# Attention kernel on one core: the query's cast at the head of ScalarE's step, its low part between two score copies

## The chip, the core and the metric

The kernel runs on one core of one Trainium2 chip, as one launch. A core has five engines that run side by side, each taking its own instructions in order: TensorE (matmuls), VectorE, ScalarE, GpSimd (POOL in the profile) and SyncE (SP), which here issues every DMA. They wait for one another on semaphores, and the kernel writes every wait by hand. The metric is the device time of the whole launch in microseconds (us). The kernel before took 2142.41 us, the median of 3 runs (2138.76 to 2143.4).

## The reference

The input x has 2 images of 512 channels and 64 x 64 = 4096 pixels, in float32. What is computed per image, cut to what matters:

```python
x0 = x
x = group_norm(x)                                # 32 groups
g = mean(softmax(x over pixels) * x)             # one value per channel
kv_in = concat([g broadcast, x])                 # 1024 channels
q = proj(proj(x));  k = proj(proj(kv_in));  v = proj(kv_in)   # to 256 channels, relu(w@x * gain + bias)
sim  = einsum('bcn,bcm->bnm', q, k) * 256 ** -0.5             # 4096 x 4096
attn = softmax(sim, axis=-1)
ctx  = einsum('bnm,bcm->bcn', attn, v)
out  = x0 + proj(ctx)                            # back to 512 channels
```

## The kernel before

An image has a projection part (queries stored to DRAM, keys and values kept on chip) and an attention part, which takes most of the time. Attention goes by tiles of 128 queries: 32 tiles an image, four to a block of 512 pixels. Products that need more precision than one matmul gives are made of two parts, a high part (a cast) and a low part (the value less the high part), and three matmuls. Each query tile is therefore loaded as `q_raw`, cast to `q_hi` by ScalarE (`q_high`, line 616) and reduced to `q_lo` by VectorE (`q_low`, line 1128); the buffers have two slots, for even and odd tiles.

The work is staggered over tiles. In step t (a step is called `i` within its block, 0 to 3):

- TensorE (`step`, line 872) computes the scores of tile t+1 in eight banks of 512 keys, turns the context of tile t-1, and multiplies the probabilities of tile t with the values, in four chunks of 1024 keys. It needs `q_lo` of tile t+1 at the start and `pt_lo` of tile t chunk by chunk.
- VectorE (`step`, line 1133) copies the eight score banks of tile t+1 (`copy_scores`), takes the row maximum (`row_max`), computes `ct_lo` of tile t-1, transposes the four chunks of tile t+1 within 32 x 32 blocks (`turn`), takes the inverse of the row sum, and computes `q_lo` of tile t+2. In the middle of the copies `finish_context` closes tile t-1.
- ScalarE (`step`, line 656) casts `ct_hi` of tile t-1, computes the four exponentials of tile t+1, casts `q_hi` of tile t+2, and then casts the four transposed chunks of tile t+1 (`pt_high`, to `pt_hi`), each as soon as its load has landed.
- GpSimd computes `pt_lo` of tile t+1 chunk by chunk (`pt_low`).
- SyncE stores the transposed chunks to a DRAM scratch and loads them back in the order that finishes the transposition (`turn_tile`, line 424). The load buffer `pt_raw` has two halves, so chunk 3 is loaded when `pt_lo` of chunk 1 is done (line 416). At the head of its step SyncE loads the query tile t+2 (`load_q`), behind the loads of the step before. In image 0 the second and the third step of a block also load pieces of the next image ahead of the query, and the fourth step loads parts of x for the output.

The first step of a block other than the first is `step_project`: it also projects the finished block, adds x and stores the output. There `turn_tile` issues the output stores between and behind the loads (`outs`).

The order on each engine is the order in which the code is written; no scheduler moves anything. `q_high` waits for its load and for the scores of the tile that used the slot before; `q_low` waits for the cast of the same tile, `dve.wait_ge(q_hi_done, t + 1)`. An image has 30 steps with a `q_high` and a `q_low`; the first two query tiles of an image are cast ahead of them (lines 609 and 610).

Of the kernel before, what the change touches and what calls it, by code (L numbers as in the profile page):

```python
# [32 lines left out]
TPB = BLK // P  # L33
NT = HW // P
NJ = HW // BLK
# [30 lines left out]
def build(nc, x, w_proj, w_glob, w_out, affine, v_affine, ident_in, group_in, out):  # L66
    with ExitStack() as ctx:
# [144 lines left out]
        def key_cols(j):  # L212
            return slice(j * BLK, (j + 1) * BLK)
# [326 lines left out]
        def _(act):  # L540
# [75 lines left out]
            def q_high(slot, pair, scored):  # L616
                act.wait_ge(q_in[slot], pair * 16 + 16)
                act.wait_ge(scores_ready, START + scored)
                nc.scalar.copy(q_hi[:, slot], q_raw[:, slot]).then_inc(q_hi_done, 1)

            def exponential(t, parity, c):
                if c == 0:
                    act.wait_ge(max_ready, START + t + 1)
                    act.wait_ge(inv_ready, START + t - 1)
                nc.scalar.activation(probs[:, c + 1], probs[:, c + 1], ACT.Exp,  # L625
                                     bias=neg_max[:, parity:parity + 1],
                                     accum_out=row_sums[:, parity, c:c + 1]).then_inc(probs_ready, 1)

            def pt_high(t, c):
                act.wait_ge(pt_in[c], t * (16 * NQ) + 16 * NQ)  # L630
                act.wait_ge(pv_done, START + t * NCH - NCH + c + 1)
                nc.scalar.copy(pt_hi[:, c].rearrange("p m (a j) -> p m a j", a=NQ),  # L632
                               pt_raw[:, c % 2].rearrange("p a m j -> p m a j")).then_inc(pt_hi_done, 1)

            def ctx_part_out(t, parity):
                act.wait_ge(pv_done, START + t * NCH + NCH)
                act.wait_ge(inv_ready, START + t + 1)
                act.wait_ge(ctx_ready, START + t)
                nc.scalar.activation(ctx_part[:], ps[:, CTX_BANK + parity, TC:2 * TC], ACT.Copy,
                                     scale=row_inv[:, parity:parity + 1]).then_inc(part_ready, 1)  # L640

            def ct_high(t, y0, i):
                act.wait_ge(ct_ready, START + t + 1)
                if i == 0:
                    act.wait_ge(o_ready, START + y0)
                nc.scalar.copy(ct_hi[:, :, i * P:(i + 1) * P], ps[:, CT_BANK, 0:TC].rearrange("p (o n) -> p o n", o=NO))\  # L646
                    .then_inc(ct_hi_done, 1)

            def project_out(g, co):
                act.wait_ge(o_ready, START + g * NC + co + 1)  # L650
                act.wait_ge(y_stored[(co + 2) % NC], START + g * 16 + (16 if co >= 2 else 0))
                nc.scalar.activation(y_out[:, co % 2], ps[:, O_BANK - co % 2], ACT.Relu,  # L652
                                     bias=aff[:, OB + co:OB + co + 1], scale=aff[:, OG + co:OG + co + 1])\
                    .then_inc(o_relu, 1)

            def step(b, blk, i, last=False, first=False):

                g = b * NBLK + blk
                t = g * TPB + i
                if not first:  # L660
                    ct_high(t - 1, g * NC, i - 1)
                for c in range(NCH):
                    exponential(t + 1, (i + 1) % 2, c)
                if not last or i < TPB - 2:
                    q_high(i % 2, g * (TPB // 2) + i // 2 + 1, t * NJ + NJ)
                pt_high(t + 1, 0)
                ctx_part_out(t, i % 2)
                for c in range(1, NCH):
                    pt_high(t + 1, c)

            def step_project(b, blk):

                g = b * NBLK + blk
                t = g * TPB
                ct_high(t - 1, (g - 1) * NC, TPB - 1)
                for c in range(NCH):
                    exponential(t + 1, 1, c)
                q_high(0, g * (TPB // 2) + 1, t * NJ + NJ)
                project_out(g - 1, 0)
                project_out(g - 1, 1)  # L680
                pt_high(t + 1, 0)
                pt_high(t + 1, 1)
                ctx_part_out(t, 0)
                project_out(g - 1, 2)
                pt_high(t + 1, 2)
                project_out(g - 1, 3)
                pt_high(t + 1, 3)
# [17 lines left out]
            def image(b, more_images):  # L705
# [42 lines left out]
                for i in range(1, TPB - 1):  # L748
                    step(b, NBLK - 1, i, True)
# [223 lines left out]
        def _(dve):  # L973
# [104 lines left out]
            def copy_scores(t, j):  # L1078

                if j % 2 == 0 and j // 2 + 1 < NCH:  # L1080
                    dve.wait_ge(turn_stored[j // 2 + 1], START + t * 16)
                if j == 0:
                    dve.wait_ge(max_ready, START + t)
                if j == 6:
                    dve.wait_ge(turned, START + t * NCH)
                dve.wait_ge(scores_ready, START + t * NJ + j + 1)
                nc.vector.tensor_scalar(score_cols(j), ps[:, S_BANK + j % RING_S], SCALE, None, ALU.mult,  # L1087
                                        ALU.max, accum_out=blk_max[:, j:j + 1]).then_inc(scores_copied, 1)

            def turn(t):  # L1090

                for c in range(NCH):
                    dve.wait_ge(probs_ready, START + t * NCH + c + 1)
                    if c == 0:
                        dve.wait_ge(turn_stored[0], START + t * 16)
                    else:
                        dve.wait_ge(turned, START + t * NCH + c)
                    nc.vector.transpose(probs[:, c].rearrange("p (r m j) -> p r m j", r=NQ, m=KT),  # L1098
                                        probs[:, c + 1].rearrange("p (m r j) -> p r m j", r=NQ, m=KT))\
                        .then_inc(turned, 1)  # L1100

            def row_max(t, parity):
                dve.wait_ge(scores_copied, START + t * NJ + NJ)
                nc.vector.tensor_reduce(neg_max[:, parity:parity + 1], blk_max[:], AX.X, ALU.max, negate=True)\  # L1104
                    .then_inc(max_ready, 1)
# [9 lines left out]
            def finish_context(t, parity):  # L1115
                dve.wait_ge(part_ready, START + t + 1)
                dve.wait_ge(ct_ready, START + t)
                nc.vector.scalar_tensor_tensor(out=ctx_row[:], in0=ps[:, CTX_BANK + parity, 0:TC],
                                               scalar=row_inv[:, parity:parity + 1], in1=ctx_part[:],
                                               op0=ALU.mult, op1=ALU.add).then_inc(ctx_ready, 1)  # L1120

            def ct_low(t, i):
                dve.wait_ge(ct_hi_done, t + 1)
                nc.vector.tensor_tensor(ct_lo[:, :, i * P:(i + 1) * P],  # L1124
                                        ps[:, CT_BANK, 0:TC].rearrange("p (o n) -> p o n", o=NO),
                                        ct_hi[:, :, i * P:(i + 1) * P].bitcast(F32), ALU.subtract).then_inc(ct_split, 1)

            def q_low(t, slot):
                dve.wait_ge(q_hi_done, t + 1)
                nc.vector.tensor_tensor(q_lo[:, slot], q_raw[:, slot], q_hi[:, slot].bitcast(F32), ALU.subtract)\  # L1130
                    .then_inc(q_split, 1)

            def step(b, blk, i, more_images, first=False, last=False):

                t = (b * NBLK + blk) * TPB + i
                parity = (i + 1) % 2
                for j in range(NJ):
                    copy_scores(t + 1, j)
                    if not first and j == 3:
                        finish_context(t - 1, (i - 1) % 2)  # L1140
                row_max(t + 1, parity)
                if not first:
                    ct_low(t - 1, (i - 1) % TPB)
                turn(t + 1)
                row_inverse(t + 1, parity)
                if not last or i < TPB - 2:
                    q_low(t + 2, i % 2)
                if more_images and i in (1, 2):
                    piece_stats(b, blk, 2 * i - 2)
                    piece_stats(b, blk, 2 * i - 1)  # L1150
# [148 lines left out]
            for n in range(NBLK):  # L1299
                dve.wait_ge(img_ready, n + 1)  # L1300
                for c in range(NC):
                    last = nc.vector.bn_stats(bn_part[:, c, n], x_img[:, c, key_cols(n)])  # L1302
# [58 lines left out]
```

## Time and profile before

The profile is that of one execution, which took 2142.15 us; the span from its first to its last instruction is 2140.4 us, and the mean granted clock of TensorE is 0.978 of its full speed.

| engine | busy us | share of the span | instructions |
|---|---|---|---|
| TensorE (PE) | 1941.5 | 91% | 9656 |
| VectorE (DVE) | 1178.9 | 55% | 2244 |
| ScalarE (ACT) | 876.4 | 41% | 1282 |
| GpSimd (POOL) | 892.4 | 42% | 516 |

DMA moves 366.98 MB. Busy shares are averages over the whole launch; an engine that is rarely busy can still be the one that others wait for, if its work stands in a row of dependent steps. Who is waited for is read from the rows below: a time line gives for each instruction its start, its duration and, where the engine stood idle before it, the idle time with the instruction that ended it.

### The profile page before, as it was taken

To read this page: it belongs to the slowest core of one execution; us is meant where nothing else is said; L and a number is where in the kernel's file an instruction comes from. 1 tells how busy PE (TensorE), PEld (TensorE's weight loads), DVE (VectorE), ACT (ScalarE), POOL (GpSimd) and SP (SyncE) were. 2 spreads that over 40 slices of the span, in tenths; PEclk is the share of its full clock that TensorE was granted. 3 is DMA by queue.
4 is the path that set the end of the run, shared out by engine and by line. 5 is a ranking of instruction groups with operands and counts; after the bars stand their busy time and mean duration, and the time that the engine had idled before them with its cause. 6 is when DMAs were issued, how large, how long until landed. Compare 5 with 4: busy or idle time off the path is not lost.

```text
span 2140.4 us, 31328 instructions
## 1 busy us (share of the span) xinstructions
PE 1941.5 (91%) x9656; PEld 1625.7 (76%) x9656; DVE 1178.9 (55%) x2244; ACT 876.4 (41%) x1282; POOL 892.4 (42%) x516
## 2 busy tenths in 40 slices
PE   0689989999999999999978999899999999999996
PEld 0568877887887878887857788778787888778784
DVE  5995655454555555555549766444544544454541
ACT  0563333434443444344447432334444444444342
POOL 0245423444443444443443452434344444434344
PEclk9989999999999999999979999999999999999998
DMA  6012246666666767676773222566676676667664
GB/s 223 20 69 69 73 120 201 201 200 195 203 205 212 211 197 209 194 211 184 224 234 122 89 69 84 170 186 192 184 208 198 195 201 192 190 197 206 193 192 137
DMA packets 358314, 366.98 MB, mean 171 GB/s; under 512 B 25600, under 2 KB 324864, under 8 KB 358272
## 3 DMA queue, kind: packets, MB, share of 16 engines
q1 hardware_dynamic: 358272, 366.46, 57.3%
q8 instruction: 21, 0.34, 0.1%
q14 instruction: 21, 0.17, 0.0%
HBM read 206.97 MB, written 159.38 MB: 171 GB/s over the span
## 4 chain that ended last, share of the span: by engine, by line
issue 42%; POOL 26%; PE 13%; DMA 5%; DVE 4%; ACT 4%; SPq 4%; POOLq 1%; ACTq 0%; DVEq 0%
POOL pt_lo L288 22%; PE ps L768 12%; DMA pt_raw<-probs_scratch 5%; SPq L420 3%; POOL y_out L246 2%; ACT probs L625 2%; DVE probs L1098 1%; POOL h_lo L263 1%; DVE bn_part L1302 1%; DVE max_part L1296 1%; ACT pt_hi L632 1%; POOL w_lo L282 1%; SPq L355 1%; ACT y_out L652 0%; DVE x_blk L978 0%
## 5 line engine op out<-in xcount | busy, mean ns | idle before, releaser
L288 POOL TENSOR_TENSOR pt_lo<-pt_raw,pt_hi 128x1024 fp32r<-128x1024 f32 x256 | 613.7, 2397 | 881.0 <-ACT pt_hi L632 880.9
L835 PE MATMUL ps<-v_hl,pt_hi 128*128 128x512 f32 x2048 | 737.8, 403 | 28.0 <-POOL pt_lo L288 27.8
L632 ACT CAST pt_hi<-pt_raw 128x1024 fp32r<-128x1024 f32 x256 | 268.7, 1050 | 930.1 <-DMA pt_raw<-probs_scratch 930.1
L1087 DVE TENSOR_SCALAR_CACHE_REDUCE probs<-ps 128x512 f32<-128x512 f32 x512 | 353.3, 691 | 414.4 <-PE ps L768 406.7
L836 PE MATMUL ps<-v_hl,pt_lo 128*128 128x256 f32 x2048 | 577.1, 282 | 0.0
L835 PEld LDWEIGHTS ps<-v_hl,pt_hi 128*128 128x128 f32 x2048 | 387.4, 189 | 124.5 <-issue 20.4
L768 PE MATMUL ps<-k_hi,q_hi 128*128 128x512 f32 x1024 | 406.9, 397 | 51.9 <-DVE q_lo L1130 44.9
L768 PE MATMUL ps<-k_hi,q_lo 128*128 128x512 f32 x1024 | 402.9, 393 | 0.0
L768 PE MATMUL ps<-k_lo,q_hi 128*128 128x512 f32 x1024 | 402.8, 393 | 0.0
L836 PEld LDWEIGHTS ps<-v_hl,pt_lo 128*128 128x128 f32 x2048 | 389.9, 190 | 0.6
L1098 DVE STREAM_TRANSPOSE probs<-probs 128x1024 f32<-128x1024 f32 x256 | 318.9, 1246 | 83.7 <-ACT probs L625 63.5
L625 ACT ACTIVATE probs<-probs,neg_max 128x1024 f32<-128x1024 f32 x256 | 291.3, 1143 | 20.2 <-DVE neg_max L1104 20.2
L768 PEld LDWEIGHTS ps<-k_hi,q_hi 128*128 128x128 f32 x1024 | 194.7, 190 | 102.6 <-issue 55.0
L768 PEld LDWEIGHTS ps<-k_hi,q_lo 128*128 128x128 f32 x1024 | 194.7, 190 | 41.7
L768 PEld LDWEIGHTS ps<-k_lo,q_hi 128*128 128x128 f32 x1024 | 194.9, 190 | 39.4
L1124 DVE TENSOR_TENSOR ct_lo<-ps,ct_hi 128x256 fp32r<-128x256 f32 x64 | 27.2, 425 | 285.6 <-ACT ct_hi L646 285.6
L263 POOL TENSOR_TENSOR h_lo<-lin,h_hi 128x512 fp32r<-128x512 f32 x60 | 81.8, 1380 | 125.2 <-DVE h_hi L998 92.7
L246 POOL TENSOR_TENSOR y_out<-y_out,x_res 128x512 f32<-128x512 f32 x64 | 85.0, 1347 | 67.6 <-ACT y_out L652 62.0
L255 POOL TENSOR_SCALAR x_blk<-x_blk,neg_mean,rstd 128x256 f32<-128x256 f32 x112 | 78.0, 711 | 81.7 <-DMA x_blk<-in_x_dram 81.7
L567 ACT ACTIVATE lin<-ps,aff 128x512 f32<-128x512 f32 x96 | 71.3, 773 | 44.7 <-PE ps L768 44.7
L978 DVE TENSOR_SCALAR x_blk<-x_img,neg_mean,rstd 128x512 f32 (+1 forms) x72 | 77.1, 1130 | 0.4 <-issue 0.2
L768 PE MATMUL ps<-w_hi,x_hi 128*128 128x256 f32 x256 | 72.7, 284 | 0.0
(126 smaller groups left out, 2115.5 us busy)
## 6 DMA issues: line engine op xcount, KB each, us to landing
probs_scratch<-probs SPq DMA_DIRECT2D x256, 512.0 KB, 3.7
pt_raw<-probs_scratch SPq DMA_DIRECT2D x1024, 128.0 KB, 3.5
x_res<-in_x_dram SPq DMA_DIRECT2D x96, 256.0 KB, 3.4
x_img<-in_x_dram SPq DMA_DIRECT2D x16, 1024.0 KB, 11.9
out_dram<-y_out SPq DMA_DIRECT2D x64, 256.0 KB, 2.5
x_blk<-in_x_dram SPq DMA_DIRECT2D x28, 512.0 KB, 3.8
q_scratch<-lin SPq DMA_DIRECT2D x32, 256.0 KB, 2.0
q_raw<-q_scratch SPq DMA_DIRECT2D x64, 128.0 KB, 2.9
```

Source lines behind the costliest of these rows:

```text
L246: nc.gpsimd.tensor_tensor(y_out[:, co % 2], y_out[:, co % 2], x_res[:, co % 2], ALU.add)\
L255: last = nc.gpsimd.tensor_scalar(x_blk[:, c, cols], x_blk[:, c, cols], neg_mean[:, c:c + 1], rstd[:, c:c + 1], ALU.add, ALU.mult)
L263: nc.gpsimd.tensor_tensor(h_lo[:, oc], lin[:, oc], h_hi[:, oc].bitcast(F32), ALU.subtract)\
L288: nc.gpsimd.tensor_tensor(pt_lo[:, c].rearrange("p m (a j) -> p m a j", a=NQ), pt_raw[:, c % 2].rearrange("p a m j -> p m a j"), pt_hi[:, ...
L625: nc.scalar.activation(probs[:, c + 1], probs[:, c + 1], ACT.Exp, bias=neg_max[:, parity:parity + 1], accum_out=row_sums[:, parity, c:c + ...
L632: nc.scalar.copy(pt_hi[:, c].rearrange("p m (a j) -> p m a j", a=NQ), pt_raw[:, c % 2].rearrange("p a m j -> p m a j")).then_inc(pt_hi_don ...
L768: last = nc.tensor.matmul(out_ap, w, m, start=(k == 0), stop=(k == n - 1))
L835: nc.tensor.matmul(bank, pt_hi[:, c, k], v_hl[:, m], start=(m == 0), stop=False)
L836: last = nc.tensor.matmul(bank[:, 0:TC], pt_lo[:, c, k], v_hl[:, m, 0:TC], start=False, stop=(m == NT - 1))
L978: last = nc.vector.tensor_scalar(x_blk[:, c], source(c), neg_mean[:, c:c + 1], rstd[:, c:c + 1], ALU.add, ALU.mult)
L1087: nc.vector.tensor_scalar(score_cols(j), ps[:, S_BANK + j % RING_S], SCALE, None, ALU.mult, ALU.max, accum_out=blk_max[:, j:j + 1]).then_i ...
L1098: nc.vector.transpose(probs[:, c].rearrange("p (r m j) -> p r m j", r=NQ, m=KT), probs[:, c + 1].rearrange("p (m r j) -> p r m j", r=NQ, m ...
```

## The change

ScalarE's cast of the query (`q_high`) moves from behind the four exponentials to the head of the step, ahead of `ct_high`, in the ordinary step and in the step with the projection. VectorE's `q_low` moves from the end of the step to the place behind the sixth score copy. No instruction is added or removed, and the waits that each carries are the same.

```diff
# ScalarE, step
                 t = g * TPB + i
+                if not last or i < TPB - 2:
+                    q_high(i % 2, g * (TPB // 2) + i // 2 + 1, t * NJ + NJ)
                 if not first:
                     ct_high(t - 1, g * NC, i - 1)
                 for c in range(NCH):
                     exponential(t + 1, (i + 1) % 2, c)
-                if not last or i < TPB - 2:
-                    q_high(i % 2, g * (TPB // 2) + i // 2 + 1, t * NJ + NJ)
                 pt_high(t + 1, 0)
# ScalarE, step_project
                 t = g * TPB
+                q_high(0, g * (TPB // 2) + 1, t * NJ + NJ)
                 ct_high(t - 1, (g - 1) * NC, TPB - 1)
                 for c in range(NCH):
                     exponential(t + 1, 1, c)
-                q_high(0, g * (TPB // 2) + 1, t * NJ + NJ)
                 project_out(g - 1, 0)
# VectorE, step
                     if not first and j == 3:
                         finish_context(t - 1, (i - 1) % 2)
+                    if j == 5 and (not last or i < TPB - 2):
+                        q_low(t + 2, i % 2)
                 row_max(t + 1, parity)
                 if not first:
                     ct_low(t - 1, (i - 1) % TPB)
                 turn(t + 1)
                 row_inverse(t + 1, parity)
-                if not last or i < TPB - 2:
-                    q_low(t + 2, i % 2)
```

On ScalarE, at the border of the third and the fourth step of a block (line numbers are those of the kernel before; ISA and REGISTER rows are waits and address arithmetic):

```order
 L632 CAST pt_hi<-pt_raw 128x1024
-L646 CAST ct_hi<-ps 128x2x128
-L623 REGISTER_ALU
-L625 ACTIVATE probs,row_sums<-probs,neg_max 128x1024 x4
-L618 ISA
-L619 CAST q_hi<-q_raw 128x256
+L618 ISA
+L619 CAST q_hi<-q_raw 128x256
+L646 CAST ct_hi<-ps 128x2x128
+L623 REGISTER_ALU
+L625 ACTIVATE probs,row_sums<-probs,neg_max 128x1024 x4
```

The first row is the fourth `pt_hi` of the step before. Behind it stood `ct_hi` and the exponentials, and now stands `q_hi` with its wait.

On VectorE, in the first step of an image, where the rows of one kind stand together (probs,blk_max are the score copies):

```order
-L1087 TENSOR_SCALAR probs,blk_max<-ps 128x512 x8
-L1104 TENSOR_REDUCE neg_max<-blk_max 128x1
-L1098 STREAM_TRANSPOSE probs<-probs 128x1024 x4
-L1110 TENSOR_REDUCE row_sum<-row_sums 128x1
-L1113 RECIPROCAL row_inv<-row_sum 128x1
-L1130 TENSOR_TENSOR q_lo<-q_raw,q_hi 128x256
+L1087 TENSOR_SCALAR probs,blk_max<-ps 128x512 x6
+L1130 TENSOR_TENSOR q_lo<-q_raw,q_hi 128x256
+L1087 TENSOR_SCALAR probs,blk_max<-ps 128x512 x2
+L1104 TENSOR_REDUCE neg_max<-blk_max 128x1
+L1098 STREAM_TRANSPOSE probs<-probs 128x1024 x4
```

`q_lo` was the last row of the step, and now stands ahead of the last two copies, the row maximum and the transpositions. The order on TensorE, GpSimd and SyncE is the same.

## Rows read from the trace of the kernel before

**Rows 1.** Busy time by engine: us, share of the span, instructions.

```profile
PE 1941.5 (91%) x9656; PEld 1625.7 (76%) x9656; DVE 1178.9 (55%) x2244; ACT 876.4 (41%) x1282; POOL 892.4 (42%) x516
```

**Rows 2.** Waits of the whole span: us in total, times, longest us.

```profile
PE ps L768 <- DVE q_lo L1130: 44.9, 29, 1.9
...
ACT q_hi L619 <- DMA q_raw<-q_scratch: 11.0, 7, 2.1
```

**Rows 3.** One block: busy us by engine (instructions), granted clock, DMA share, GB/s.

```profile
1645.89:1744.91 99.02, 96.03 (x481) 80.43 (x480) 48.70 (x104) 41.41 (x65) 43.55 (x21) 1.00 0.67 196
```

**Rows 4.** Time line of ScalarE, image 1: start us, us, instruction [idle before, releaser].

```profile
1670.73 1.05 ACT L632 CAST pt_hi<-pt_raw 128x1024 fp32r<-128x1024 f32 x1 [2.56 <-DMA pt_raw<-probs_scratch]
...
1695.06 1.05 ACT L632 CAST pt_hi<-pt_raw 128x1024 fp32r<-128x1024 f32 x1 [2.71 <-DMA pt_raw<-probs_scratch]
1696.02 0.37 ACT L646 CAST ct_hi<-ps 128x256 fp32r<-128x256 f32 x1
1696.28 1.15 ACT L625 ACTIVATE probs<-probs,neg_max 128x1024 f32<-128x1024 f32 x1
...
1719.40 1.05 ACT L632 CAST pt_hi<-pt_raw 128x1024 fp32r<-128x1024 f32 x1 [2.54 <-DMA pt_raw<-probs_scratch]
...
1720.61 1.16 ACT L625 ACTIVATE probs<-probs,neg_max 128x1024 f32<-128x1024 f32 x1
```

**Rows 5.** Time line of VectorE, the same step of image 1.

```profile
1688.57 0.69 DVE L1087 TENSOR_SCALAR_CACHE_REDUCE probs<-ps 128x512 f32<-128x512 f32 x1 [0.66 <-PE ps L768]
...
1691.30 0.69 DVE L1087 TENSOR_SCALAR_CACHE_REDUCE probs<-ps 128x512 f32<-128x512 f32 x1 [0.67 <-PE ps L768]
...
1692.03 0.16 DVE L1104 TENSOR_REDUCE neg_max<-blk_max 128x1 f32<-128x8 f32 x1
...
1697.55 5.30 DVE L1098 STREAM_TRANSPOSE probs<-probs 128x1024 f32<-128x1024 f32 x4 [0.71 <-ACT probs L625]
...
1703.02 0.43 DVE L1130 TENSOR_TENSOR q_lo<-q_raw,q_hi 128x256 fp32r<-128x256 f32 x1
```

**Rows 6.** Time line of ScalarE, steps with a late query load, both images.

```profile
935.71 1.05 ACT L632 CAST pt_hi<-pt_raw 128x1024 fp32r<-128x1024 f32 x1 [2.31 <-DMA pt_raw<-probs_scratch]
...
942.90 0.41 ACT L619 CAST q_hi<-q_raw 128x256 fp32r<-128x256 f32 x1 [1.32 <-DMA q_raw<-q_scratch]
...
961.49 1.05 ACT L632 CAST pt_hi<-pt_raw 128x1024 fp32r<-128x1024 f32 x1 [2.42 <-DMA pt_raw<-probs_scratch]
...
1974.24 0.39 ACT L619 CAST q_hi<-q_raw 128x256 fp32r<-128x256 f32 x1
```

**Rows 7.** Time line of VectorE at the heads of the two attention parts.

```profile
286.43 0.16 DVE L1104 TENSOR_REDUCE neg_max<-blk_max 128x1 f32<-128x8 f32 x1
...
1336.89 0.69 DVE L1087 TENSOR_SCALAR_CACHE_REDUCE probs<-ps 128x512 f32<-128x512 f32 x1
...
1337.50 0.69 DVE L1087 TENSOR_SCALAR_CACHE_REDUCE probs<-ps 128x512 f32<-128x512 f32 x1
```

**Rows 8.** Time line of ScalarE, an exponential that waits for the row maximum.

```profile
286.62 1.16 ACT L625 ACTIVATE probs<-probs,neg_max 128x1024 f32<-128x1024 f32 x1 [10.09 <-DVE neg_max L1104]
```

**Rows 9.** Time line of SyncE's DMA issues: loads of the query.

```profile
939.86 0.38 SPq L399 DMA_DIRECT2D q_raw<-q_scratch  x1
...
960.34 0.38 SPq L399 DMA_DIRECT2D q_raw<-q_scratch  x1
...
1673.52 0.41 SPq L399 DMA_DIRECT2D q_raw<-q_scratch  x1
...
1971.72 0.41 SPq L399 DMA_DIRECT2D q_raw<-q_scratch  x1
```

**Rows 10.** The tile q_raw: time of its loads from issue to landing.

```profile
DMA to landing us min/median/max: 2.2/2.9/4.8
```

**Rows 11.** Two stretches behind a wait of TensorE, columns as in rows 3.

```profile
344.00:346.00 2.00, 1.83 (x5) 1.52 (x6) 2.00 (x5) 0.00 (x0) 0.00 (x0) 0.64 1.00 292
346.00:348.00 2.00, 2.00 (x6) 1.54 (x6) 1.12 (x3) 0.00 (x0) 0.00 (x0) 0.51 1.05 236
```

## The prediction

> **What bounds the kernel now.** I read four views: the busy times, the table of waits, the stretch of one block, and the time lines of single engines. The busy times make TensorE look like the bound, at 91% of the span [rows 1], and the table of waits shows what the change is about: TensorE waited 29 times for the query's low part, 44.9 us together [rows 2]. Inside one block of four steps TensorE is busy for 96.03 of 99.02 us at a granted clock of 1.00 [rows 3], so it has 3 us of room in a block and no more. Whether those waits are time that can be had depends on what else is late, and the time line of ScalarE answers that.
>
> On ScalarE every step has the same joint [rows 4]. The fourth cast pt_hi starts (1695.06), the cast ct_hi follows 0.96 us later (1696.02), and the first exponential of the next tile starts 1.22 us after the cast (1696.28). One step on it is the same: cast at 1719.40, exponential at 1720.61. The reader is to see that the exponential starts as soon as ScalarE has done the fourth cast, not when its input is there: the row maximum it needs was begun at 1692.03 and took 0.16 us [rows 5], 4 us earlier. Of the 60 steps that the change touches, 58 have the distance of 1.22 us; the other two, the first of each image, have no ct_hi and start 0.95 us after the cast.
>
> So the period is a ring: exponential, transpositions (from 1697.55 [rows 5]), store, load, pt_hi and pt_lo of chunks 0 and 1, load of chunk 3 into the buffer that chunk 1 leaves, the fourth pt_hi, the next exponential. It takes 24.34 us from 1695.06 to 1719.40 [rows 4], and TensorE is not in it. TensorE waits for the low part because it is a little faster than the ring. Shorten that wait and TensorE meets the next thing the ring has not delivered, pt_lo. What counts is therefore what the change does to the stretch between the fourth pt_hi and the first exponential.
>
> **The change part by part.** *ScalarE.* The cast q_hi moves from behind the four exponentials to the joint itself, ahead of ct_hi. At its old place it was covered: after it ScalarE waits several us for the transposed probabilities. At the new place it stands in the ring, 0.41 us [rows 6].
>
> *VectorE.* The subtraction q_lo moves from the end of the step, where it starts at 1703.02, to a place behind the sixth score copy [rows 5]. That copy starts at 1688.57, and the two left would end with a row maximum at 1692.03. But q_lo needs the q_hi of the same step, and in ScalarE's order that q_hi comes behind the fourth pt_hi, 1695.06 + 0.96 = 1696.02 at the earliest. VectorE is in order, so copies seven and eight, the row maximum, ct_lo and the transpositions queue behind a q_lo that waits from about 1689.3 on. For whom? The exponential needs that row maximum, so the four us of room are gone and the exponential waits for a series that begins at the joint.
>
> The series, counted from the start of the fourth pt_hi: 0.96 to q_hi [rows 4]; 0.41 for q_hi [rows 6] and 0.03 to hand over, as from a row maximum that ends at 286.59 to an exponential at 286.62 [rows 7, 8]; 0.43 for q_lo [rows 5]; 0.61 from copy seven to copy eight, the pitch of copies that don't wait, 1336.89 to 1337.50 [rows 7]; 0.73 from copy eight to the row maximum, 1691.30 to 1692.03 [rows 5]; 0.19 from there to the exponential, 286.43 to 286.62 [rows 7, 8]. Sum 3.36 us, against 1.22 before: **2.14 us more in each step.** ct_hi (0.37) lies beside the series, and ct_lo beside the first exponential. The trace has no copy behind a q_lo: overlap of the two may take 0.14 off, longer hand-overs may add as much, so 2.0 to 2.3. The steps with both moved instructions are the 64 casts less the two ahead of each image's first step: 60. **60 x 2.14 = 128 us.**
>
> *SP's queue.* q_hi needs its load, which SP issues behind the loads of the fourth chunk, in some steps also behind output stores or x loads. At its old place that was hidden under the exponentials, but for 7 waits of 11.0 us [rows 2]. At the new place it is not:
> - Second step of a block, image 1, blocks 1 to 7 (7 steps): the load waits for the last two output stores and is issued at 1673.52 [rows 9], when the fourth pt_hi began at 1670.73 [rows 4]. A load of this kind took at most 2.52 us, 1971.72 [rows 9] to a q_hi that started unhindered at 1974.24 [rows 6]. So q_hi starts at 1676.04, not at 1671.69: 4.35 us late (4.0 with the shortest landing, 2.2 [rows 10]). 7 x 4.35 = 30 us.
> - The same 7 steps of image 0 have two x loads in front too. There q_hi is seen waiting: load at 939.86 [rows 9], cast at 942.90, fourth pt_hi at 935.71 [rows 6], so 942.90 - 936.67 = 6.23 us late. Something comes back: in those steps the late load also held up the stores of the transposed chunks, and the ring took 25.78 us from 935.71 to 961.49 [rows 6] against 24.34. With ScalarE held up, SP is done ahead of the stores: 1.44 less. 7 x (6.23 - 1.44) = 34 us.
> - Third and fourth steps of image 0 and fourth steps of image 1 (21 steps) have two x loads ahead: issued at 960.34 [rows 9]; with the 3.04 us of the waiting load above it lands at 963.38, where q_hi could start at 961.49 + 0.96 = 962.45 [rows 6]: 0.93 late. 21 x 0.93 = 20 us. By the shortest and longest landing, 2.2 and 4.8 [rows 10], it is 0.09 or 2.69.
> - The other 25 steps issue it 2 us and more ahead of the fourth pt_hi, and nothing waits.
>
> *TensorE.* Its wait for q_lo goes, and waits for pt_lo take its place. A ring that is longer by over 2 us a step leaves it with 5 us and more of room a step, so its own work sets nothing. Costed at nothing; what that would cost if the clock gave way is the third rival.
>
> **Sum.** 128 + 30 + 34 + 20 = 212 us. Against the profiled execution (2142.15 us, its span 2140.4) that is 2354; the median of the runs, 2142.41, is the same within 0.3 us. With the low ends (2.0; 0.09; 4.0; twice the give-back) it is 120 + 2 + 28 + 23 = 173, so 2315; with the high ones (2.3; 2.69; 4.35; no give-back) 138 + 56 + 30 + 44 = 268, so 2410.
>
> **The rivals.** *First: TensorE's waits are the bound, and they go.* For it: 91% busy, 44.9 us of waits. Then 2142 - 45 = 2097 us. The point that decides is whether a q_hi stands ready when copy six ends. Against it: q_hi's place behind the fourth pt_hi, 7 us after copy six. The Trainium skill, "Perfetto Trace Analysis", Optimization Strategy, has one find the gaps of the most contended engine and make what blocks it start sooner. By that rule the result would be this rival's; the time line of ScalarE speaks against it.
>
> *Second: the order costs, but the query loads don't show.* For it: without x loads in front they are short, and with the whole ring later each may find an emptier queue. Against it: the 14 late loads are issued behind output stores that belong to the same ring. Then 2142 + 128 = 2270 us.
>
> *Third: the clock gives way.* TensorE will wait more often, and behind the longest of its waits for q_lo the granted clock fell to 0.64 and 0.51 in two stretches of 2 us, the lower of its two levels, 1.2 GHz, for most of them [rows 11]: 0.36 x 2 + 0.49 x 2 = 1.7 us of work lost. One fall in a step fits into the room; from about three in every step on TensorE becomes the bound, some 2 us a step above the ring: 2354 + 60 x 2.2 = 2486 us. The Trainium skill, "TensorE: Matmul & The Clock Gate", What's actually happening, says the gate passes half the pulses after TensorE has been idle; the row agrees in the level.
>
> *Fourth: the ring has room that I don't see,* the exponential's delay is taken up later, and the time stays at 2142. Against it: the joint is the same in all 60 steps.
>
> **How the numbers follow.** Forecast 0.78, second rival 0.12, third 0.05, first 0.03, fourth 0.02. A measurement of this kernel tells about 0.2% from no change; only the first rival is faster, only the fourth the same: faster 0.03, same 0.02, slower 0.95. The likeliest's own range, 2315 to 2410, does not hold 0.8, so the range goes down to the second rival: 2265 to 2410.
>
> **What would show it.** After: VectorE waits for q_hi in front of q_lo some 60 times, about 7 us each; the exponential waits for the row maximum, about 3.4 us behind the start of the fourth pt_hi; ScalarE's waits for the query load grow from 11 to some 100 us in 35 steps, longest in the second step of a block; TensorE's waits for q_lo are gone and those for pt_lo grow past 150 us; the ring takes 26.5 us in a plain step. I am wrong if exponentials still start 1.2 us after the fourth pt_hi, or if TensorE's waits shrink in sum.

## The result and the profile after

The changed kernel takes 2421.11 us, the median of 4 runs (2416.34 to 2424.47), against 2140.59 for the kernel before in the same comparison: a ratio of 1.131, 95% interval 1.129 to 1.134. It is slower, as forecast, but by 280 us where 212 were worked out, and 2421 lies 11 us above the end of the range, 2410. The profiled execution took 2422.39 us, its span 2420.6.

The page of the changed kernel, busy time by engine, which answers to [rows 1]:

```profile
PE 2021.3 (84%) x9656; PEld 1653.2 (68%) x9656; DVE 1211.7 (50%) x2244; ACT 886.3 (37%) x1282; POOL 885.3 (37%) x516
```

In 280 us more TensorE is busy for 80 us more, at a mean granted clock of 0.953 instead of 0.978; the busy times of the other engines differ by 33 us at most. One block of four steps, from its second step to that of the next, columns as in [rows 3], takes 117.84 us instead of 99.02, and TensorE stands idle for 16 of them:

```profile
2221.94:2339.78 117.84, 101.40 (x480) 82.02 (x479) 51.51 (x104) 42.13 (x64) 43.38 (x21) 0.96 0.56 165
```

The waits of the changed kernel (us in total, times, longest us), which answer to [rows 2]:

```profile
DVE q_lo L1130 <- ACT q_hi L619: 596.2, 60, 12.5
ACT probs L625 <- DVE neg_max L1104: 180.5, 62, 10.1
...
PE ps L835 <- POOL pt_lo L288: 112.1, 118, 9.8
...
ACT q_hi L619 <- DMA q_raw<-q_scratch: 99.1, 36, 6.5
PE ps L768 <- DVE ct_lo L1124: 97.2, 16, 7.1
...
PE ps L768 <- DVE probs L1087: 78.5, 41, 3.9
```

TensorE's 44.9 us of waits for q_lo are gone, and its waits for pt_lo, ct_lo and free score banks stand at 288 us. VectorE waits for q_hi in all 60 steps, 9.9 us each, and the exponentials wait for the row maximum.

Now the joint of a step without a late query load. ScalarE, answering to [rows 4]:

```profile
2192.35 1.04 ACT L632 CAST pt_hi<-pt_raw 128x1024 fp32r<-128x1024 f32 x1 [2.88 <-DMA pt_raw<-probs_scratch]
2193.30 0.40 ACT L619 CAST q_hi<-q_raw 128x256 fp32r<-128x256 f32 x1
2193.61 0.37 ACT L646 CAST ct_hi<-ps 128x256 fp32r<-128x256 f32 x1
2197.55 1.15 ACT L625 ACTIVATE probs<-probs,neg_max 128x1024 f32<-128x1024 f32 x1 [3.58 <-DVE neg_max L1104]
```

VectorE in the same step, answering to [rows 5]:

```profile
2193.73 2.37 DVE L1130 TENSOR_TENSOR q_lo<-q_raw,q_hi 128x256 fp32r<-128x256 f32 x1 [9.72 <-ACT q_hi L619]
2196.02 0.68 DVE L1087 TENSOR_SCALAR_CACHE_REDUCE probs<-ps 128x512 f32<-128x512 f32 x1
...
2196.63 0.68 DVE L1087 TENSOR_SCALAR_CACHE_REDUCE probs<-ps 128x512 f32<-128x512 f32 x1
...
2197.35 0.16 DVE L1104 TENSOR_REDUCE neg_max<-blk_max 128x1 f32<-128x8 f32 x1
```

And GpSimd at that moment:

```profile
2193.47 2.35 POOL L288 TENSOR_TENSOR pt_lo<-pt_raw,pt_hi 128x1024 fp32r<-128x1024 f32 x1 [1.55 <-ACT pt_hi L632]
```

The first exponential starts 5.20 us behind the fourth pt_hi, where 3.36 had been worked out and 1.22 stood before. The series is the forecast one but for one member: q_lo lasts 2.37 us, not 0.43. It started 0.26 us after GpSimd's pt_lo of the fourth chunk, and it ended at 2196.10, 0.28 us after that pt_lo, which ended at 2195.82. Of the 60 moved q_lo, 46 started while GpSimd ran a pt_lo, last between 0.60 and 2.40 us, and each ends 0.27 to 0.29 us behind that pt_lo. The other 14 last 0.42 or 0.43. They are the second steps of blocks 1 to 7 of both images, in which the query load is so late that pt_lo is over first (ScalarE, VectorE and GpSimd of one such step):

```profile
932.09 1.05 ACT L632 CAST pt_hi<-pt_raw 128x1024 fp32r<-128x1024 f32 x1 [2.05 <-DMA pt_raw<-probs_scratch]
...
939.35 0.41 ACT L619 CAST q_hi<-q_raw 128x256 fp32r<-128x256 f32 x1 [6.21 <-DMA q_raw<-q_scratch]
...
941.66 1.15 ACT L625 ACTIVATE probs<-probs,neg_max 128x1024 f32<-128x1024 f32 x1 [1.64 <-DVE neg_max L1104]
```

```profile
939.79 0.42 DVE L1130 TENSOR_TENSOR q_lo<-q_raw,q_hi 128x256 fp32r<-128x256 f32 x1 [10.08 <-ACT q_hi L619]
```

```profile
934.29 2.39 POOL L288 TENSOR_TENSOR pt_lo<-pt_raw,pt_hi 128x1024 fp32r<-128x1024 f32 x1
```

There q_hi started 6.3 us later than ScalarE was ready for it (forecast 6.23), and the exponential 2.31 us behind q_hi (forecast 2.40).

### The profile page after: what moved, and what is told of

It reads as the page before. It is cut to its first block, busy times and chain, and to the rows that moved or that the text cites. A ratio compares the mean times of both kernels' runs of the same rounds, so it can differ in the third digit from the quotient of the medians.

```text
span 2420.6 us, 31328 instructions
## 1 busy us (share of the span) xinstructions
PE 2021.3 (84%) x9656; PEld 1653.2 (68%) x9656; DVE 1211.7 (50%) x2244; ACT 886.3 (37%) x1282; POOL 885.3 (37%) x516
## 4 chain that ended last, share of the span: by engine, by line
issue 47%; POOL 22%; PE 12%; DMA 5%; ACT 4%; DVE 4%; SPq 4%; POOLq 1%; ACTq 0%; DVEq 0%
POOL pt_lo L288 19%; PE ps L768 11%; SPq L420 3%; ACT probs L625 2%; DMA pt_raw<-probs_scratch 2%; POOL y_out L246 2%; DMA q_raw<-q_scratch 2%; DVE probs L1098 1%; DVE probs L1087 1%; DVE bn_part L1302 1%; SPq L355 1%; DMA x_img<-in_x_dram 1%; POOL w_lo L282 1%; POOL h_lo L263 1%; ACT pt_hi L632 0%
## 5 line engine op out<-in xcount | busy, mean ns | idle before, releaser
L835 PE MATMUL ps<-v_hl,pt_hi 128*128 128x512 f32 x2048 | 754.7, 409 | 112.7 <-POOL pt_lo L288 112.1
L768 PE MATMUL ps<-k_hi,q_hi 128*128 128x512 f32 x1024 | 414.0, 404 | 78.5 <-DVE probs L1087 78.5
L1087 DVE TENSOR_SCALAR_CACHE_REDUCE probs<-ps 128x512 f32<-128x512 f32 x512 | 335.7, 686 | 213.0 <-PE ps L768 173.6
L1130 DVE TENSOR_TENSOR q_lo<-q_raw,q_hi 128x256 fp32r<-128x256 f32 x64 | 90.7, 1420 | 596.2 <-ACT q_hi L619 596.2
L768 PE MATMUL ps<-ct_hi,wo_hi 128*128 128x512 f32 x128 | 65.7, 514 | 97.7 <-DVE ct_lo L1124 97.2
L768 PEld LDWEIGHTS ps<-ct_hi,wo_hi 128*128 128x128 f32 x128 | 31.5, 246 | 110.0 <-DVE ct_lo L1124 102.1
L1118 DVE SCALAR_TENSOR_TENSOR ctx_row<-ps,row_inv,ctx_part 128x256 f32<-128x256 f32 x64 | 30.9, 483 | 122.0 <-ACT ctx_part L639 122.0
```

What stands on the lines that cost most here:

```text
L768: last = nc.tensor.matmul(out_ap, w, m, start=(k == 0), stop=(k == n - 1))
L835: nc.tensor.matmul(bank, pt_hi[:, c, k], v_hl[:, m], start=(m == 0), stop=False)
```

## The experiments

Two theories stood against each other on the missing 68 us: q_lo is held by the pt_lo that runs on GpSimd, or by something else that runs in the same moment (ScalarE's ct_hi, the transfers). And the ground under both, that a ring closed at this joint sets the period and not TensorE, had only been read from time lines.

**ScalarE's part alone** (e1_cast_only): the cast at the head as in the change, `q_low` back at the end of VectorE's step.

```diff
# VectorE, step
-                    if j == 5 and (not last or i < TPB - 2):
-                        q_low(t + 2, i % 2)
...
+                if not last or i < TPB - 2:
+                    q_low(t + 2, i % 2)
```

> ScalarE's part of the change alone: the cast q_hi stands at the head of the step, q_lo stays at the end of VectorE's step. Theory (a ring from exponential to exponential sets the period, and in the whole change q_lo was held while GpSimd computed pt_lo): the cast itself adds 0.40 us to the joint in 60 steps (24 us), and the waits for the query load add about 4.3 us in 7 steps, 4.8 in 7 and 1.4 in 21 (30 + 33 + 30), together 117 us: about 2258 us. The rest of the changed kernel's 280 us, some 163, then belongs to q_lo's new place. First rival (the cast's place carries it all): 2421 us. Second rival (TensorE sets the period, ScalarE's joint has room): 2142 us.

Measured 2253.93 us, ratio 1.052 (1.050 to 1.054). ScalarE at a joint without a late load:

```profile
1883.96 1.05 ACT L632 CAST pt_hi<-pt_raw 128x1024 fp32r<-128x1024 f32 x1 [2.81 <-DMA pt_raw<-probs_scratch]
1884.92 0.40 ACT L619 CAST q_hi<-q_raw 128x256 fp32r<-128x256 f32 x1
1885.22 0.36 ACT L646 CAST ct_hi<-ps 128x256 fp32r<-128x256 f32 x1
1885.49 1.16 ACT L625 ACTIVATE probs<-probs,neg_max 128x1024 f32<-128x1024 f32 x1
```

The exponential comes 1.53 us behind pt_hi, 0.31 later than before, since the casts overlap a little. In 60 steps that is 19 us. The rest of the 111 us are the late loads: 99.4 us of waits in 36 steps, of which 8 come back elsewhere in the ring. So the cast's place is dear for its load more than for itself, and about 167 us of the change belong to q_lo's place.

**GpSimd waits for q_lo** (e2_pt_lo_waits): the changed kernel, with the two kept apart in time.

```diff
# GpSimd, pt_low
                 for c in chunks:
+                    if q_first and c == NCH - 1:
+                        pool.wait_ge(q_split, t + 3)
```

> The changed kernel, with one wait more: GpSimd starts pt_lo of the fourth chunk only when q_lo of the step is done. Theory (q_lo lasts up to 2.4 us instead of 0.43 because it is held until the pt_lo that runs at that moment ends): every q_lo lasts 0.43 us again, the first exponential starts 3.4 us behind the fourth pt_hi in the 25 steps with a punctual cast (5.2 in the changed kernel) and about 4.7 in the 21 steps with a cast at 2.4, which is 46 + 11 us less: about 2364 us, near the 2354 of the prediction. Rival (q_lo is stretched by something else that runs then, ScalarE's ct_hi or the transfers): q_lo keeps its 2.4 us and the time is 2421 us or more, since pt_lo comes later.

Measured 2361.17 us, ratio 1.101 (1.099 to 1.104): a wait more, and 60 us faster than the changed kernel. VectorE at a joint:

```profile
2027.76 0.42 DVE L1132 TENSOR_TENSOR q_lo<-q_raw,q_hi 128x256 fp32r<-128x256 f32 x1 [9.67 <-ACT q_hi L621]
...
2028.71 0.68 DVE L1089 TENSOR_SCALAR_CACHE_REDUCE probs<-ps 128x512 f32<-128x512 f32 x1
...
2029.52 0.41 DVE L1126 TENSOR_TENSOR ct_lo<-ps,ct_hi 128x256 fp32r<-128x256 f32 x1
```

GpSimd at the same joint:

```profile
2028.35 2.35 POOL L290 TENSOR_TENSOR pt_lo<-pt_raw,pt_hi 128x1024 fp32r<-128x1024 f32 x1 [2.32 <-DVE q_lo L1132]
```

All 60 moved q_lo are back at 0.42 or 0.43, though ct_hi still runs beside them (here from 2027.64) and the transfers go on: it was pt_lo that held them. What is left of the cost is the bare series and the late loads (99.6 us of waits in 36 steps). The rows show one thing more: the eighth copy and ct_lo, a subtraction of the same size, run beside pt_lo at 0.68 and 0.41. The copy reads PSUM (the memory of the tiles `ps`, into which TensorE writes its results), and ct_lo reads one operand from there; q_lo reads both from SBUF, the on-chip memory of the other tiles.

**The early load** (e6_load_early): in the changed kernel SyncE issues the query load one step earlier, in `turn_tile` behind the loads of the second chunk; the issue at the head of the step is taken out.

```diff
# SyncE, turn_tile
                 load_turned(t, parity, 1)
+                if tile is not None:
+                    sp.wait_ge(q_split, t + 1)
+                    load_q(b_image[0], tile, slot)
                 outs(1)
```

> The changed kernel with the query load issued one step earlier, behind the loads of the second chunk; q_hi and q_lo stay where the change put them. Theory (a held q_lo ends with the fourth pt_lo, whenever it began before that): in the 46 steps with a row maximum at 5.0 us behind the fourth pt_hi nothing changes, though 21 of them had a late cast; only the 14 second steps of a block gain, 4.3 us in 7 and 2.4 in 7, 47 us together: about 2374 us. Rival (each wait for the load costs its full length): the 21 late casts give 1.4 us each as well, and the 14 second steps their whole 6.2 and 4.4 us: about 2317 us.

Measured 2358.63 us, ratio 1.102 (1.099 to 1.104), 15 us below the expectation and 42 above the rival's. The 46 steps kept their 5.2 us, whether their cast had been late in the changed kernel or not, as expected. The expectation had put the 14 second steps at 5.2 too, but they came to 3.9 on average. There GpSimd has two additions of x ahead of its fourth pt_lo, and in 12 of the 14 q_lo is held by the second of them, which ends earlier (VectorE, then GpSimd):

```profile
2054.15 1.19 DVE L1133 TENSOR_TENSOR q_lo<-q_raw,q_hi 128x256 fp32r<-128x256 f32 x1 [3.32 <-ACT q_hi L622]
```

```profile
2052.52 2.54 POOL L246 TENSOR_TENSOR y_out<-y_out,x_res 128x512 f32<-128x512 f32 x2
```

q_lo ends at 2055.34, 0.28 us behind the additions, which end at 2055.06. In the other two it lasts 0.43 and 0.47 us. 14 times the 1.3 us are 18, about the difference.

**Early load and GpSimd's wait together** (e7_load_early_pt_lo_waits): the two edits above at once, which leaves the bare series in all but the second steps of a block.

> The run with the early load, and in addition GpSimd's fourth pt_lo waits for q_lo. Theory: neither late loads nor held subtractions are left, and what remains is the series cast, subtraction, two copies, row maximum at the joint: first exponential 3.3 us behind the fourth pt_hi instead of 1.2, 60 x 2.05 = 123 us: about 2265 us. Rival (the series has more in it that the two covers hid): 2300 us or more.

Measured 2270.26 us, ratio 1.059 (1.057 to 1.061). ScalarE at a joint, the first row and the exponential:

```profile
2004.98 1.05 ACT L637 CAST pt_hi<-pt_raw 128x1024 fp32r<-128x1024 f32 x1 [2.60 <-DMA pt_raw<-probs_scratch]
...
2008.24 1.15 ACT L630 ACTIVATE probs<-probs,neg_max 128x1024 f32<-128x1024 f32 x1 [1.64 <-DVE neg_max L1109]
```

3.26 us, against 3.36 forecast from rows of the kernel before. All of the 46 steps have this distance, so the bare series costs 2.05 us a step and not 2.14. The sum, 129 us over the kernel before against the prediction's 128, agrees closer than its parts: 60 x 2.05 would be 123, some 11 come on top in the second steps of a block, where GpSimd's additions hold q_lo in 13 of 14 and the joint takes up to 4.4 us, and 4 are given back in the rest of the ring.

Four kernels and the changed one show where the time lies. In each I took for the 60 steps the distance from the fourth pt_hi to the first exponential, less that of the kernel before ("joint"), and the rest of the ring likewise:

| kernel | joint, us | rest of the ring, us | sum | span over before |
|---|---|---|---|---|
| changed | 287.4 | -11.4 | 276.0 | 280.2 |
| cast alone | 121.5 | -7.8 | 113.7 | 110.5 |
| GpSimd waits | 226.4 | -8.5 | 217.9 | 220.3 |
| early load | 222.5 | -4.4 | 218.1 | 216.7 |
| early load, GpSimd waits | 133.8 | -4.2 | 129.6 | 130.9 |

The two columns divide the time from the first joint of an image to its last, so their sum has to follow the span (within 5 us here) whatever causes the delay. What they show is the place: all of the added time lies at the joint, and the rest of the ring did not grow in any of the five.

**The early query without the joint** (e3_q_early): load as in the early load, `q_high` behind the second `pt_high` of the step before, `q_low` between the copies as in the change. `step_project` and the head of an image are changed to match.

```diff
# ScalarE, step
-                if not last or i < TPB - 2:
-                    q_high(i % 2, g * (TPB // 2) + i // 2 + 1, t * NJ + NJ)
...
                     pt_high(t + 1, c)
+                    if c == 1 and not last:
+                        q_high((i + 1) % 2, g * (TPB // 2) + (i + 3) // 2, t * NJ + 2 * NJ)
```

> What the change was after, without its place at the joint: the query load is issued one step earlier, behind the loads of the second chunk, q_hi is cast behind the second pt_hi of the step before, and q_lo stands between the sixth and the seventh copy as in the changed kernel. Theory (the ring sets the period): TensorE's waits for q_lo are gone, its waits for pt_lo grow instead, exponentials start 1.2 us behind the fourth pt_hi as before, and the time is that of the kernel before, 2140 us, or up to 20 more where a held q_lo makes the row maximum later than the joint. Rival (TensorE's 45 us of waits are the bound): 2097 us.

Measured 2148.37 us, ratio 1.003 (1.001 to 1.004), 5 us more than the kernel before. TensorE waits for q_lo no more, and nothing is won by it: its waits for pt_lo and ct_lo, 38 us in the kernel before, stand at 78.

```profile
PE ps L840 <- POOL pt_lo L288: 40.0, 30, 8.8
...
PE ps L773 <- DVE ct_lo L1129: 38.0, 16, 3.1
```

VectorE, GpSimd and ScalarE around one joint:

```profile
1716.76 2.42 DVE L1135 TENSOR_TENSOR q_lo<-q_raw,q_hi 128x256 fp32r<-128x256 f32 x1
...
1720.44 0.16 DVE L1109 TENSOR_REDUCE neg_max<-blk_max 128x1 f32<-128x8 f32 x1
```

```profile
1716.50 2.40 POOL L288 TENSOR_TENSOR pt_lo<-pt_raw,pt_hi 128x1024 fp32r<-128x1024 f32 x1 [1.34 <-ACT pt_hi L635]
```

```profile
1723.15 1.05 ACT L635 CAST pt_hi<-pt_raw 128x1024 fp32r<-128x1024 f32 x1 [2.69 <-DMA pt_raw<-probs_scratch]
...
1724.37 1.16 ACT L628 ACTIVATE probs<-probs,neg_max 128x1024 f32<-128x1024 f32 x1
```

q_lo is held here as well, by the pt_lo of chunk 1, but it is over before the joint: the row maximum is there at 1720.60, and the exponential starts 1.22 us behind the fourth pt_hi. The same held instruction that costs up to 1.9 us a step in the changed kernel costs next to nothing here: 7 of the 60 joints, all in second steps of a block, are longer, by 3.5 us together.

**Two exponentials ahead of the fourth cast** (e4_exp_first): the kernel before, with the ring opened at its joint.

```diff
# ScalarE, step
                 for c in range(NCH):
                     exponential(t + 1, (i + 1) % 2, c)
+                    if c == 1 and not first:
+                        pt_high(t, NCH - 1)
...
-                for c in range(1, NCH):
+                for c in range(1, NCH if last and i == TPB - 2 else NCH - 1):
                     pt_high(t + 1, c)
```

`step_project` is changed in the same way.

> The kernel before, with one thing moved on ScalarE: the fourth pt_hi of a step stands behind the first two exponentials of the next step instead of ahead of them; q_hi and q_lo stay where they were. Theory (the ring sets the period, and this joint closes it): the first exponential starts when the row maximum is there, 3 to 5 us earlier, the ring no longer binds, TensorE does, and its waits for q_lo (45 us) and a good part of the rest go: about 2090 us. Rival (TensorE is the bound already and ScalarE's order has room): 2140 us, or more if the later fourth pt_hi makes TensorE wait for pt_lo.

Measured 2060.27 us, ratio 0.962 (0.960 to 0.963): faster than both kernels, and 30 us more so than expected. ScalarE at a joint:

```profile
1561.35 0.37 ACT L646 CAST ct_hi<-ps 128x256 fp32r<-128x256 f32 x1 [1.16 <-PE ps L849]
1562.06 1.15 ACT L625 ACTIVATE probs<-probs,neg_max 128x1024 f32<-128x1024 f32 x1 [0.34 <-DVE neg_max L1107]
...
1564.35 1.04 ACT L632 CAST pt_hi<-pt_raw 128x1024 fp32r<-128x1024 f32 x1
```

One block, columns as in [rows 3]:

```profile
1536.65:1631.77 95.12, 95.12 (x481) 80.34 (x480) 48.01 (x103) 42.03 (x64) 43.63 (x20) 1.00 0.69 204
```

The exponential now waits for the row maximum, which comes from TensorE's scores, and TensorE is busy through the whole block. Over the span its idle time (span less busy time) fell from 198.9 to 138.4 us and its busy time from 1941.5 to 1924.1, the mean granted clock rising from 0.978 to 0.984; the expectation had counted little more than the waits for q_lo.

**The order and the early query together** (e5_exp_first_q_early).

> The order with two exponentials ahead of the fourth pt_hi, together with the early query (load, q_hi and q_lo as in the run with the early query). Theory: with the ring opened, TensorE waits for q_lo only 3 us in all, so an earlier q_lo has nothing to give; held by GpSimd between the copies it makes the row maximum later, which now starts the exponentials. The time is that of the order alone, 2060 us, or up to 40 more. Rival (an earlier q_lo helps once the ring no longer covers it): below 2055 us.

Measured 2061.84 us, ratio 0.963 (0.961 to 0.964), the interval overlapping that of the order alone. With the ring open TensorE waits for q_lo only twice, 3.2 us together, so an earlier q_lo has next to nothing left to give.

## Why the prediction was wrong

The way the time went, and the place, were right; one term of the sum was too small.

- *The ring sets the period, and TensorE's 45 us can't be had.* Held, as long as the ring is closed. The early query took TensorE's waits for q_lo away, other waits took their place, and no time came of it; when the ring was opened, 83 us did.
- *The series at the joint, 2.14 us a step.* Its members and their order held; one was mis-sized. **The step that failed is "0.43 for q_lo": in the changed kernel it took 0.60 to 2.40 us in 46 of the 60 steps.** The row of the kernel before starts at 1703.02 [rows 5], where GpSimd stood idle, as the line below shows; the new place lies right behind the fourth pt_hi, where pt_lo of the same chunk starts at once. In these 46 steps the joint grew by 184.8 us; forecast were 46 x 2.14 and 20 for late loads, 118. The 67 us between are the miss. The bounds set on the series, 2.0 to 2.3, were those of overlap and hand-over; a held instruction was not among them.
- *The late loads.* As waits they came out as forecast: 99.1 us in 36 steps, against "some 100 us in 35". But in the steps with a moderately late load (22, forecast were 21) they cost nothing on top, as q_lo would not have ended before pt_lo anyway; the early load showed it. The 20 us of that term were no cost of their own.
- *The second steps of a block.* 14 x 2.14 and 64 for the loads make 94 forecast; measured 102.6 at the joint less 10.1 given back, 92.5.
- *The signs to look for.* VectorE's waits were 9.9 us and not 7; TensorE's waits for pt_lo 112 and not 150, with 176 more on ct_lo and score banks; the plain ring 28.3 us and not 26.5.
- *The clock.* It did fall, to 0.96 over the block shown, and TensorE still stood idle for 16 us of that block.

GpSimd around 1703.02 in the kernel before, idle for 10.49 us up to 1709.08:

```profile
1709.08 2.41 POOL L288 TENSOR_TENSOR pt_lo<-pt_raw,pt_hi 128x1024 fp32r<-128x1024 f32 x1 [10.49 <-ACT pt_hi L632]
```

The trace of the kernel before showed what was missed, at the head of the first image: two q_lo together (VectorE), the second beside an h_lo (GpSimd), another subtraction of two buffers.

```profile
267.47 1.86 DVE L1130 TENSOR_TENSOR q_lo<-q_raw,q_hi 128x256 fp32r<-128x256 f32 x2
```

```profile
267.63 1.41 POOL L263 TENSOR_TENSOR h_lo<-lin,h_hi 128x512 fp32r<-128x512 f32 x1 [1.43 <-DVE h_hi L1009]
```

The two take 1.86 us instead of 0.85 and end at 269.33, 0.29 behind the h_lo. It showed it in the attention part too: in 14 steps with the projection q_lo lasts 0.61 to 0.63 us and ends 0.28 us behind an addition on GpSimd (VectorE, then GpSimd):

```profile
1652.64 0.62 DVE L1130 TENSOR_TENSOR q_lo<-q_raw,q_hi 128x256 fp32r<-128x256 f32 x1
```

```profile
1651.68 1.29 POOL L246 TENSOR_TENSOR y_out<-y_out,x_res 128x512 f32<-128x512 f32 x1 [3.49 <-ACT y_out L652]
```

The view of the tile says it too, in min/median/max:

```profile
L1130 DVE TENSOR_TENSOR q_lo<-q_raw,q_hi x64: 404/426/1519, 267.5 to 2076.5; 128x256 fp32r<-128x256 f32 x64
```

A maximum of 1519 ns beside a median of 426 asks for its neighbour. The Trainium skill, "SBUF — State Buffer", Who interferes with whom, states the rule outright: a VectorE instruction with two SBUF inputs contends with a GpSimd instruction that reads SBUF, by an exclusive lock in which the order of issue decides who is blocked. The traces agree: q_lo started behind pt_lo in all 46 steps and ended 0.28 us behind it, and ct_lo, with one input from PSUM, stayed at 0.41 beside a pt_lo.

Had q_lo been counted as ending with that pt_lo, an estimate from the rows would have put the exponential of these 46 steps at 5.2 us instead of 3.36 and made the late loads there free: 46 x 1.84 less 20, about 65 us more, which is the miss but for 2.

## What to carry to other kernels

Before asking what an engine waits for, follow one step of the pipeline round until it meets itself: the waits of an engine outside that ring, TensorE's here, are the effect of the period and not its cause. An instruction that is moved into the ring takes its load, its queue and everything behind it on its engine along, and its duration must be read beside what runs on the other engines at the new place, not at the old one. And where a ring closes by program order alone, as with exponentials that stood behind a cast they did not need, the order is the thing to change.

## What the hardware showed

VectorE's subtraction of two SBUF operands was stretched from 0.42 to as much as 2.40 us in the changed kernel by a GpSimd subtraction that had started before it, and ended 0.27 to 0.29 us behind it in all 46 cases, wherever in the pt_lo it had begun. GpSimd's additions, which read two SBUF buffers as well, held it in the same way (0.62 instead of 0.43 us in 14 steps of the kernel before). Score copies and the ct_lo subtraction, with an operand in PSUM, ran beside a pt_lo at their usual 0.68 and 0.41 us.
